# Gated cross-attention and coupling network on one core: low parts on GpSimd, moved projections and banks, coupling units in pairs

**Trace summary.** One profiled execution on the slowest core, in us unless ns is written; L12 is line 12 of the kernel. 1 busy time (PEld: TensorE's weight loads), 2 busy tenths in 40 slices (PEclk: granted clock), 3 DMA queues, 4 the chain that ended last, 5 costly groups with the idle time before them and its releaser, 6 DMA issues.

```text
span 265.7 us, 5749 instructions
## 1 busy us (share of the span) xinstructions
PE 240.7 (91%) x1970; PEld 173.6 (65%) x1970; DVE 192.0 (72%) x478; ACT 167.5 (63%) x362; POOL 127.3 (48%) x194
## 2 busy tenths in 40 slices
PE   6879768999999999999999799999999898999970
PEld 5767556667768777777776576766675666565540
DVE  5589856778898899898888875931411429998876
ACT  2355425566766867867768647778486546656764
POOL 5998940194182182180070160085094699991002
PEclk9999977999999999999999889999999999999996
DMA  6874456115406304304204200000000000000044
GB/s 159 279 235 161 160 140 201 63 33 191 134 1 201 128 0 165 122 4 151 96 4 163 84 2 2 4 2 2 2 1 0 0 2 0 1 0 4 0 155 162
DMA packets 24726, 21.37 MB, mean 80 GB/s; under 512 B 3850, under 2 KB 24666, under 8 KB 24698
## 3 DMA queue, kind: packets, MB, share of 16 engines
q1 hardware_dynamic: 23126, 19.93, 23.0%
q10 hardware_dynamic: 1044, 0.93, 1.1%
q0 software_dynamic: 528, 0.14, 0.4%
HBM read 5.97 MB, written 2.10 MB: 30 GB/s over the span
## 4 chain that ended last, share of the span: by engine, by line
PE 58%; DVE 26%; ACT 4%; DVEq 4%; issue 4%; DMA 1%; ACTq 1%
PE bank L675 19%; PE bank L779 10%; PE bank L710 8%; PE bank L826 8%; DVE neg_max L1404 7%; DVE mixed L1634 4%; PE bank L669 4%; PE bank L718 3%; DVE x L1599 2%; DMA x<-in_L_xattn_Wq_dram 1%; PE bank L855 1%; DVE x L1436 1%; DVE q_lo L1452 1%; DVE uv L1622 1%; PE bank L804 1%
## 5 line engine op out<-in xcount | busy, mean ns | idle before, releaser
L1404 DVE TENSOR_REDUCE neg_max<-bank 128x2 f32<-128x512 f32 x128 | 81.9, 682 | 20.5 <-PE bank L710 20.3
L1200 ACT ACTIVATE probs<-bank 128x512 f32<-128x512 f32 x128 | 69.8, 602 | 10.6 <-PE bank L718 10.2
L710 PE MATMUL bank<-k_st,q_st 63*128 63x256 f32 x256 | 47.5, 311 | 3.1 <-ACT probs L1200 1.7
L718 PE MATMUL bank<-q_st,k_st 64*128 64x256 f32 x256 | 47.6, 313 | 0.0
L710 PEld LDWEIGHTS bank<-k_st,q_st 63*128 63x128 f32 x256 | 33.3, 187 | 20.1 <-issue 10.1
L557 POOL TENSOR_SCALAR xn<-x_in,mean_var,rstd 128x256 f32<-128x256 f32 x14 | 17.1, 1225 | 45.7 <-PE bank L669 45.4
L718 PEld LDWEIGHTS bank<-q_st,k_st 64*128 64x128 f32 x256 | 33.0, 187 | 3.0 <-issue 2.7
L779 PE MATMUL bank<-probs,v_sl 128*32 128x256 f32 x512 | 32.6, 396 | 0.0
L542 POOL TENSOR_TENSOR var_eps<-mean_var_all,eps 128x2 f32<-128x2 f32 x8 | 1.6, 196 | 60.6 <-DVE mean_var_all L1447 60.6
L855 PE MATMUL bank<-v_sl,w_sb 128*128 128x512 f32 x48 | 23.6, 614 | 0.5 <-ACT v_sl L1102 0.5
L779 PEld LDWEIGHTS bank<-probs,v_sl 128*32 128x32 f32 x512 | 15.3, 113 | 11.6 <-issue 1.5
(11 more groups left out here) (203 smaller groups left out, 524.6 us busy)
## 6 DMA issues: line engine op xcount, KB each, us to landing
q_st<-q_hi SPq DMA_DIRECT2D x32, 128.0 KB, 2.1
k_st<-k_hi SPq DMA_DIRECT2D x30, 128.0 KB, 2.1
x_in<-in_x_dram SPq DMA_DIRECT2D x8, 256.0 KB, 3.1
c_in<-in_ctx_dram SPq DMA_DIRECT2D x8, 256.0 KB, 3.1
q_st<-q_lo SPq DMA_DIRECT2D x16, 128.0 KB, 2.1
k_st<-k_lo SPq DMA_DIRECT2D x16, 128.0 KB, 2.1
out_dram<-x SPq DMA_DIRECT2D x4, 256.0 KB, 2.2
out_dram<-x SPq DMA_DIRECT2D x7, 128.0 KB, 1.8
```

The source lines that it names most:

```text
L710: return nc.tensor.matmul(psum[:, t * S:(t + 1) * S], q_st[b.ring][rows, j, t * P:(t + 1) * P], k_st[b.ring][rows, j, :], start=True, stop ...
L718: return nc.tensor.matmul(st_bank[e][:, i * S:(i + 1) * S], k_st[c.ring][rows, 2 * g + i, t * P:(t + 1) * P], q_st[c.ring][rows, 2 * g + i ...
L1200: nc.scalar.activation(probs[:, j, 2 * e_row:2 * e_row + 2, :].rearrange("p i s -> p (i s)"), st_bank[e_row][:, :], ACT.Exp, scale=DK ** - ...
L1404: nc.vector.tensor_reduce(neg_max[:, j // 4, i, j % 4, :], max_psum(b, j, i)[:, :].rearrange("p (t s) -> p t s", t=TC), AX.X, ALU.max, neg ...
```

**Old kernel.**

| quantity | value |
|---|---|
| time, median of 3 runs (lowest to highest) | 267.17 us (266.89 to 267.44) |
| the profiled execution: time, span of its trace | 267.53 us, 265.7 us |
| PE busy | 240.7 us (91%) |
| DVE / ACT / POOL busy | 192.0 (72%) / 167.5 (63%) / 127.3 us (48%) |
| one full step, 105.0 to 124.4 us: PE / DVE / ACT / POOL busy of 19.4 us | 19.03 / 16.89 / 14.15 / 7.36 us |
| change from step 7 to step 8, 142 to 159 us: PE busy of 17.0 us, granted clock | 15.52 us, 0.90 |
| units, 236 to 251 us: PE / DVE / ACT busy of 15.0 us | 14.97 / 13.22 / 9.60 us |
| the end, 251.0 to 265.7 us: PE / DVE / ACT busy of 14.7 us | 6.56 / 10.58 / 8.32 us |

**Reference program.**

```python
# x, ctx: (8, 256, 256) f32; 16 heads of 16; all weights f32
def attention(h, ctx):                     # per batch and head
    q, k, v = heads(h @ Wq.T + bq), heads(ctx @ Wk.T + bk), heads(ctx @ Wv.T + bv)
    p = softmax(q @ k.T / sqrt(16))
    return merge(p @ v) @ Wo.T + bo

def coupled(h):                            # three cycles of a small network
    gf = sigmoid(gelu(gelu(mean(h, 1) @ gw1 + gb1) @ gw2 + gb2) @ gw3 + gb3)
    out = h
    for _ in range(3):
        tf = sigmoid(gelu(gelu(gelu(out @ w1 + b1) @ w2 + b2) @ w3 + b3) @ w4 + b4)
        c = 0.1 + arange * (0.7 * gf + 0.3 * tf - 0.5) * 2
        out = out + c * twist(out)         # twist permutes quarters of a row, with signs
    return out

x = x + tanh(g_xattn) * attention(layernorm(x), ctx)
x = x + tanh(g_ffn) * coupled(layernorm(x))
```

**Patch.** In the steps, ACT makes a second, full-precision copy of q and k (`whole`) for batches from 3 on, and GpSimd takes the low part from it in place of DVE; the bank is then free when the copies are made. `probs` has 6 buffers in place of 8. The query bank moves from the third shared bank to the second. The values' projection is spread over slots 1 and 2, the state is transposed at the head of slot 3, and x before the outputs in slot 6. The row maxima of batch 6 are stored from SP's queue like all others, no longer from ACT's. From unit 3 on, units run in pairs on PE, ACT and DVE with a second set of banks; DVE mixes both units of a pair before it prepares their coefficients and finishes their tiles. Two of the nine ACT scalings come before the last `tanh`, in place of three.

```diff
 N2 = 2 * S
+PROBS = 6
+WHOLE_FROM = 3
 EPS = 1e-5
...
         max_t = [sb(f"max_t{half}", [2 * HC * TC, P], F32R) for half in range(2)]
-        probs = sb("probs", [P, 8, 4, S])
+        probs = sb("probs", [P, PROBS, 4, S])
+        whole = [sb(f"whole_{name}", [P, C, S]) for name in "qk"]
         o_t = sb("o_t", [P, 2, G, S])
...
              ("max0", "B", max_t_copied, 2, 1), ("o_a", "C", o_normed, 2, 1)],
-            [("c_t", "A", ct_lo_done, 1, 1), ("k", "A", k_lo_done, 2, 2), ("x_t", "A", x_t_copied, 1, 1)],
-            [("v", "B", v_done, 1, 1), ("x2_t", "E", state_ready, 2, 2), ("y", "D", x2_done, 1, 1), ("q", "A", q_lo_done, 2, 2)],
+            [("c_t", "A", ct_lo_done, 1, 1), ("k", "A", k_lo_done, 2, 2), ("x_t", "A", x_t_copied, 1, 1), ("q", "A", q_lo_done, 2, 2)],
+            [("v", "B", v_done, 1, 1), ("x2_t", "E", state_ready, 2, 2), ("y", "D", x2_done, 1, 1)],
         ]
 
-        TURNS = {(2, "c_t"): (k_lo_done, 2 * 3), (2, "v"): (q_lo_done, 2 * 3), (2, "max0"): (v_done, 2),
-                 (2, "q"): (max_t_copied, 3), (2, "o_a"): (wo_bv_added, 1), (TAIL, "x2_t"): (uv_done, TP), (TAIL, "y"): (ot_lo_done, B)}
+        def whole_count(at):
+
+            return C * (1 if at.base == 1 else at.base - WHOLE_FROM + 2)
+
+        TURNS = {(2, "c_t"): (q_lo_done, 2 * 3), (2, "v"): (k_lo_done, 2 * 3), (2, "k"): (v_done, 2), (2, "max0"): (ct_lo_done, 4),
+                 (2, "o_a"): (wo_bv_added, 1), (3, "v"): (max_t_copied, 3), (TAIL, "x2_t"): (uv_done, TP), (TAIL, "y"): (ot_lo_done, B)}
 
...
             if use == "v":
-                return misc[1] if n == 0 else misc[2]
+                return misc[1] if n < 2 else misc[2]
+            if use == "c_t":
+                return misc[2] if n == 3 else misc[1]
+            if use == "q":
+                return misc[2] if n < 3 else misc[1]
             if use == "y":
                 return misc[2] if n < B - 1 else misc[0]
             if use == "x2_t":
                 return misc[2] if n < B - 2 else misc[1]
-            return {"o_a": misc[0], "o_b": misc[0], "o_nt": misc[0], "c_t": misc[1], "k": misc[1], "q": misc[2]}[use]
+            return {"o_a": misc[0], "o_b": misc[0], "o_nt": misc[0], "k": misc[1]}[use]
 
...
             return misc[1] if n < TP else uv_bank[n % 2]
+
+        FIRST_PAIR = 3
+
+        def of_unit(n, first, second):
+
+            return second if n > FIRST_PAIR and n % 2 == 0 else first
+
+        l2_of = lambda n: of_unit(n, l2_bank, uv_bank[0])
+        l3_of = lambda n: of_unit(n, l3_bank, gl_bank)
+        l4_of = lambda n: of_unit(n, l4_bank, uv_bank[1])
+
+        def bank_released(pe, n, signal, first_signal, first_count):
+
+            if n == FIRST_PAIR + 1:
+                pe.wait_ge(first_signal, first_count)
+            elif n >= 1:
+                pe.wait_ge(signal, n if n <= FIRST_PAIR else n - 1)
 
...
 
-                if at.base == B - 2 and half == 0:
-                    return
                 sp.wait_ge(max_t_copied, at.count(2, half + 1))
...
 
+            def low_part(at, i, hi, lo, done):
+
+                pool.wait_ge(full_done[i], whole_count(at))
+                if at.base == WHOLE_FROM:
+                    pool.wait_ge(done, at.count(2, 0))
+                nc.gpsimd.tensor_tensor(lo[:, at.u, :, :], whole[i][:, :, :], hi[:, at.u, :, :].bitcast(FP32), ALU.subtract
+                                        ).then_inc(done, C)
+
             def fill_others():
...
                 a, d = st.batch("A"), st.batch("D")
+                if WHOLE_FROM <= st.base < B:
+                    low_part(At(st.base), 0, q_hi, q_lo, q_lo_done)
                 if d:
                     residual(d)
+                if a and a.base >= WHOLE_FROM:
+                    low_part(a, 1, k_hi, k_lo, k_lo_done)
                 if st.base == LAST:
...
                     pe.wait_ge(exp_done, 16 * B)
-                if n >= 1:
-                    pe.wait_ge(g1_done, 2 * n)
                 for co in range(C):
+                    if n >= 1:
+                        pe.wait_ge(g1_done, 2 * (n - 1) + co + 1)
                     for k in range(TP):
...
                 pe.wait_ge(g1_done, 2 * n + 2)
-                if n >= 1:
-                    pe.wait_ge(g2_done, n)
+                bank_released(pe, n, g2_done, uv_done, TP * PAIRS - 1)
                 for ci in range(C):
-                    last = nc.tensor.matmul(l2_bank[:, :], w2_sb[:, ci, :], h1[n % 2][:, ci, :],
+                    last = nc.tensor.matmul(l2_of(n)[:, :], w2_sb[:, ci, :], h1[n % 2][:, ci, :],
                                             start=(ci == 0), stop=(ci == C - 1))
...
                             project_v(st, b, 0)
-                            project_v(st, b, 1)
                         if a and st.base > 1:
                             transpose_context(st, a)
                     if j == 2:
+                        if b and st.base > 1:
+                            project_v(st, b, 1)
                         if d:
                             transpose_outputs(st, d, 1)
+                    if j == 3:
                         if e:
                             transpose_state(st, e)
-                    if j == 3:
                         if d:
...
                     if j == 6:
+                        if a and st.base > 1:
+                            transpose_x(st, a)
                         if c:
                             transpose_outputs(st, c, 0)
-                        if a and st.base > 1:
-                            transpose_x(st, a)
                     if j == 7 and a and st.base > 1:
...
             layer2(3)
-            for n in range(5, UNITS):
+            layer2(4)
+            for n in range(FIRST_PAIR + 2, UNITS - 1, 2):
                 layer1(n)
                 layer3(n - 2)
-                layer2(n - 1)
+                layer3(n - 1)
+                layer1(n + 1)
                 layer4(n - 2)
+                layer4(n - 1)
+                layer2(n)
+                layer2(n + 1)
+            layer1(UNITS - 1)
+            layer3(UNITS - 3)
             layer3(UNITS - 2)
+            layer4(UNITS - 3)
+            layer4(UNITS - 2)
             layer2(UNITS - 1)
-            layer4(UNITS - 2)
             layer3(UNITS - 1)
...
 
+            def copy_whole(at, i, use, lo_done):
+
+                if at.base > WHOLE_FROM:
+                    act.wait_ge(lo_done, at.count(2, 0))
+                copy_full(i, whole[i], bank_for(use, at))
+
             def copy_full(i, dst, psum):
...
                 nc.scalar.copy(max_t[half][:, :], max_bank(at, use)[0:2 * HC * TC, 0:P]).then_inc(max_t_copied, 1)
-                if at.base == B - 2 and half == 0:
-                    act.wait_ge(max_t_copied, at.count(2, 1))
-                    for i in range(2):
-                        act.dma_start(q_st[at.ring][MAX_ROWS[i]:P:GROUP_ROWS, 0:HC // 2, :].bitcast(FP32),
-                                      max_t[0][i * HC * TC:(i + 1) * HC * TC, :].bitcast(FP32)).then_inc(max_stored[0], 16)
 
...
                             act.wait_ge(st_ready, c.count(16, 2 * j + i + 1))
-                            if i == 0 and c.base > 0:
-                                act.wait_ge(pv_done, c.count(8, j - 7))
+                            if i == 0 and (c.base > 0 or j >= PROBS):
+                                act.wait_ge(pv_done, c.count(8, j - PROBS + 1))
                             e_row = 1 - i
-                            nc.scalar.activation(probs[:, j, 2 * e_row:2 * e_row + 2, :].rearrange("p i s -> p (i s)"),
+                            nc.scalar.activation(probs[:, c.count(8, j) % PROBS, 2 * e_row:2 * e_row + 2, :].rearrange("p i s -> p (i s)"),
                                                  st_bank[e_row][:, :], ACT.Exp, scale=DK ** -0.5).then_inc(exp_done, 1)
                     if j == 0:
+                        if WHOLE_FROM <= st.base < B:
+                            copy_whole(At(st.base), 0, "q", q_lo_done)
                         if d:
                             copy_outputs(d, 1)
                     if j == 1:
                         if c:
                             copy_max(c, 1, "max1")
+                    if j == 2:
+                        if b and st.base > 1:
+                            act.wait_ge(v_ready, b.count(2, 2))
+                        if a and st.base > 1:
+                            copy_context(a)
                         if b and st.base > 1:
                             copy_values(b)
-                    if j == 2 and a and st.base > 1:
-                        copy_context(a)
                     if j == 3:
                         if d:
                             copy_normed(d)
+                        if e:
+                            copy_state(e, bank_for("x2_t", e))
                         if a and st.base > 1:
                             split_k(a)
                     if j == 4:
-                        if e:
```

(78 more changed lines are left out.)

**Outcome.** The kernel now needs 2.9% less time.

The changed kernel takes 259.77 us (259.0 to 263.89), the kernel before beside it 267.31 us (266.89 to 267.73): ratio 0.9708, 95% interval 0.9678 to 0.9739, so 2.9% faster. One of the four executions, 263.89 us, had a mean granted clock of 0.964 against 0.983 to 0.988 in the others, and the ratio leaves it out; the profiled one, 259.0 us, is the fastest of them. Its span is 256.8 us against 265.7.

The account below looks back on a forecast made before the run. PE was taken to set the time in the full steps, so only its waits could come back there. The terms summed as 267.2 - 1.2 - 2.4 + 1.3 = 264.9 us, range 262.4 to 267.6 us.

Parts of the forecast that it names:

- Full steps: Five full steps: PE sets the time, so only its waits come back; 0.25 us each, 1.2 us saved.
- two short waits of PE for DVE: Full steps: query projection behind the residual sum reading its bank, and normed outputs' transpose; about 0.2 us each.
- Step 7 to 8: Passage from step 7 to 8: ACT's stop in issuing the maxima's DMAs goes, with the clock's fall behind; 2.4 us saved.
- Units: Units and the end: pairing has almost no wait to fill and delays the finish; 1.3 us lost.
- The other side: Steps: ACT's extra q and k copies cost 0.4 us a step, maxima wait lowers clock; 268.2 us, slower chance 0.18.

**Why the prediction was wrong.**

The direction was right, the size was not: 267.2 to 264.9 us was forecast, 267.3 to 259.8 was measured. The prediction summed the five full steps, the passage from step 7 to 8, and the units. Its failing step is that list: step 2, where 4.95 of the 8.9 us between the two profiles lie, was not in it.

- **Main cause, left out of the sum: step 2.** There the values of batch 1 were projected into the bank that held the queries of batch 2, so PE stood 1.86 us until DVE had read them, and the clock then fell to 0.50 twice. The change gives them the bank whose previous user is released earlier. With that one part put back the changed kernel takes 263.09 us in place of 259.77; with that part alone the kernel before takes 262.57 in place of 267.38. Filling the kernel before's wait with 16 transposes whose result nobody reads, so that only the clock is helped, gave 2.2 us. The size hangs on the clock: step 2 took 19.50 us in the changed kernel's profile, but 20.98 in another run with the same order, in which the clock fell all the same. The profile before had shown the place: two 7s in the clock's row, at 33 to 46 us. The Trainium skill ("TensorE: Matmul & The Clock Gate", the section "HAM oscillation — how this bites in real kernels") describes a wait, there for a DMA, after which the next products start at the halved clock, and by it a stretch at the halved clock costs half its length. The trace nearly agrees: pairs of the values' products start 0.43 us apart at 0.50 and 0.24 us apart at 1.00.
- **Full steps, 0.25 us for each of five, 1.2 us: right in kind, half in size.** The prediction counted two short waits of PE for DVE and held that nothing else could be given back, as PE was busy 19.03 of 19.4 us. Steps 3 to 6 fell from 78.66 to 76.31 us, 2.35 us, or 0.6 us each. The two waits, 1.5 us over these steps, fell to 0.2 us, and 0.3 us of waits for the values' copy came in, as forecast. But PE's busy time for the same products fell as well, from 76.94 to 75.59 us; why, no run shows. The reason was not DVE's relief: with the low parts on DVE again these steps took 76.50 us. The order of banks and projections gave some 2.2 us. Taking the low parts to GpSimd was worth 1.4 us over the whole kernel by the medians and 1.5 by the profiles, of which 0.77 us was a single wait in step 2 for the keys' low part. GpSimd takes 1,291 ns for what DVE did in two operations of about 475 ns that read the bank. The Trainium skill ("GPSIMD Engine Reference", section 3.1) puts a two-input operation there at about twice DVE's time. The trace is near that where DVE does the same operation: a subtraction of 128x512 values that lie in SBUF takes it 680 to 691 ns in step 8. The slower engine cost no time: GpSimd was busy 7.36 of a step's 19.4 us before and 10.82 of 19.0 us after.
- **Step 7 to 8, 2.4 us: mis-sized, 0.8 us measured.** The prediction took ACT's DMA issue and the halved clock behind it as the cost, and allowed 0.7 us of wait for the maxima to land. That wait is 1.40 us. The 32 value products did fall from 3.40 to 1.93 us, and behind them the changed kernel is 1.90 us ahead; but DVE is busy 7.79 of the 8 us there, PE waits for its row maxima, and 0.80 us is left at the end of step 8. The fall of the clock was thus worth less than the products lose by it: in the kernel with single units, whose steps are the same and in whose profile it did fall here, these products took 3.07 us and steps 7 and 8 38.50 us, against 38.08 without a fall. With the store back on ACT's queue the time is 259.80 us, the same.
- **Units, 1.3 us lost: the mechanism was right, the size was not.** The finish is longer, as forecast, since a tile of unit 10 is scaled after the last tanh: from the last tanh to the end 7.99 us, with single units 6.34. But the pairs bring the last tanh 1.36 us forward, where the prediction saw no wait to fill, as PE was busy 14.97 of 15.0 us. PE's idle time did stay, 4.3 us up to that tanh; its busy time is 79.67 us with pairs and 81.02 with single units, for the same products. A busy time near the whole was no floor. Net 0.29 us lost in the profiles, and none in the medians (260.17 us with single units).
- **The other side** (ACT's two more copies holding up exponentials by 0.4 us a step) did not happen: ACT was busy 15.56 of 19.0 us in a step and the steps were shorter. How the 268.2 us given for that case add up, the prediction doesn't say: 0.4 us on each of five steps makes 2.0 us, and the other terms aren't named.

**What to carry to other kernels.**

Sum a change over every stretch it touches, the short first steps included, and read the clock's row before choosing the stretches. A digit below 9 in the middle of the span says where to look, not what it is worth: behind the two 7s lay a wait of 1.86 us whose removal gave 3.0 to 4.0 us in that step, a fall in the place of the two 8s cost the changed steps only some 0.4 us, with DVE busy nearly throughout. Nor is a busy share near 100% a floor: PE's busy time fell for the same products at the same clock. Where stages share buffers, look first at who releases the buffer that the next product needs; another assignment gave more than taking work off the engine that was late. A wait that cannot be removed may be worth filling with products that nothing reads: 16 of them gave 2.2 us here.

**What the runs showed of the hardware.**

The clock does not fall at the same places in every execution. The kernel with single units has the changed kernel's instructions up to step 8, and the same wait of 1.1 us for the queries' low part, yet in its profile the clock was at 0.50 in step 2, which took 20.98 us against 19.50:

```profile
36.00:38.00 2.00, 2.00 (x13) 1.77 (x13) 1.18 (x2) 1.08 (x2) 0.00 (x0) 0.50 0.40 79
```

At step 8's start the changed kernel's wait of 1.40 us left the clock at 1.00. In the kernel with single units the same wait was followed by a fall, and in the one with the store on ACT's queue two waits of 0.79 and 0.69 us were. The rows with single units:

```profile
144.34 0.48 PE L748 MATMUL bank<-k_st,q_st 63*128 63x256 f32 x1 [1.41 <-DMA q_st<-max_t]
...
145.47 3.07 PE L817 MATMUL bank<-probs,v_sl 128*32 128x256 f32 x32
```

```profile
144.00:146.00 2.00, 1.66 (x16) 1.23 (x20) 1.89 (x8) 1.48 (x4) 0.50 (x2) 0.60 0.04 8
```

So differences of 1 to 2 us between two profiles of such a kernel can be the clock alone, and a comparison of one profile each does not settle them.
